# A vision tower with soft experts: the combine of one group of images and the attention of the next as one stage, and the first expert's hidden tiles in two column parts

**Profile.** The page is one execution under the profiler, slowest core; times in us unless marked ns, Lnnn a source line. Parts: engine busy times, 40 slices in busy tenths (PEclk is TensorE's granted clock), DMA queues, the critical chain, the costliest instruction groups (busy, mean ns, idle before and its releaser), DMA issues.

```text
span 1418.3 us, 24292 instructions
## 1 busy us (share of the span) xinstructions
PE 1319.1 (93%) x8077; PEld 1130.7 (80%) x8077; DVE 955.8 (67%) x1871; ACT 821.7 (58%) x1643; POOL 393.2 (28%) x315
## 2 busy tenths in 40 slices
PE   5878989999998889999999898999999798999998
PEld 4767658898897658888898666888889665888888
DVE  6667767677757776778767675877784776443433
ACT  3145876665535776556544677566553588555552
POOL 0002124444301114445400213354510212444420
PEclk9889999999999999999999999999999999999999
DMA  4000014343200003434300003433400001333310
GB/s 156 23 1 1 1 50 137 125 129 111 72 31 1 1 30 126 128 114 130 96 8 24 0 1 109 133 118 115 128 22 31 1 0 53 108 92 100 98 40 31
DMA packets 90384, 94.80 MB, mean 67 GB/s; under 512 B 6804, under 2 KB 82120, under 8 KB 90312
## 3 DMA queue, kind: packets, MB, share of 16 engines
q1 hardware_dynamic: 90312, 93.90, 21.6%
HBM read 86.03 MB, written 4.21 MB: 64 GB/s over the span
## 4 chain that ended last, share of the span: by engine, by line
PE 83%; DVE 9%; ACT 4%; issue 2%; SPq 1%; DMA 1%; DVEq 0%; ACTq 0%
PE ps L488 24%; PE ps L490 23%; PE ps L489 23%; PE ps L493 7%; PE ps L703 6%; PE ps L507 2%; DVE dT L1536 1%; ACT dT L1022 1%; ACT d L860 0%; DVE sm L1429 0%; DVE mx L1431 0%; DVE v_lo L1205 0%; DVE xT_lo L1205 0%; DVE slot_lo L1546 0%; DVE yT_lo L1205 0%
## 5 line engine op out<-in xcount | busy, mean ns | idle before, releaser
L488 PE MATMUL ps<-w_hi,hT_lo 128*128 128x256 f32 x1024 | 293.0, 286 | 0.7
L490 PE MATMUL ps<-w_hi,hT_hi 128*128 128x256 f32 x1024 | 289.5, 283 | 0.0
L489 PE MATMUL ps<-w_lo,hT_hi 128*128 128x256 f32 x1024 | 289.1, 282 | 0.0
L1050 ACT ACTIVATE ps<-ps,b1T 128x512 f32<-128x512 f32 x256 | 167.9, 656 | 130.1 <-PE ps L490 129.9
L439 POOL TENSOR_TENSOR w_lo<-w_in,w_hi 128x512 fp32r<-128x512 f32 x128 | 165.0, 1290 | 252.7 <-ACT w_hi L860 252.6
L444 POOL TENSOR_TENSOR w_lo<-w_in,w_hi 128x512 fp32r<-128x512 f32 x128 | 165.9, 1296 | 241.6 <-DVE w_hi L1560 241.6
L1205 DVE TENSOR_TENSOR hT_lo<-ps,hT_hi 128x512 fp32r<-128x512 f32 x256 | 173.9, 687 | 78.4 <-ACT hT_hi L860 69.6
L488 PEld LDWEIGHTS ps<-w_hi,hT_lo 128*128 128x128 f32 x1024 | 195.2, 191 | 22.1 <-DVE eo_f L1567 11.1
L488 PE MATMUL ps<-slot_hi,w_lo 128*128 (+1 forms) x512 | 204.5, 399 | 2.6 <-DVE slot_lo L1546 2.6
L489 PEld LDWEIGHTS ps<-w_lo,hT_hi 128*128 128x128 f32 x1024 | 195.3, 191 | 9.7
L490 PE MATMUL ps<-slot_hi,w_hi 128*128 (+1 forms) x512 | 201.9, 394 | 0.0
(11 more groups left out here) (272 smaller groups left out, 2619.0 us busy)
## 6 DMA issues: line engine op xcount, KB each, us to landing
w_in<-in_L_ffn_w_dram SPq DMA_DIRECT2D x256, 256.0 KB, 2.8
xrow<-in_x_dram SPq DMA_DIRECT2D x14, 768.0 KB, 4.8
b_b<-in_L_ffn_b_dram SPq DMA_DIRECT2D x32, 128.0 KB, 3.0
out_dram<-hres SPq DMA_DIRECT2D x16, 256.0 KB, 2.0
gray<-gray SPq DMA_DIRECT2D x28, 112.0 KB, 2.3
x_p<-in_x_dram SPq DMA_DIRECT2D x2, 768.0 KB, 4.8
sn_n<-n_L_ffn_slot_embeds_dram SPq DMA_DIRECT2D x1, 1024.0 KB, 9.2
gray<-gray SPq DMA_DIRECT2D x28, 15.0 KB, 2.1
```

The lines of the kernel that those rows point to most:

```text
L488: nc.tensor.matmul(o, w_lo, x_hi, start=first, stop=False, skip_group_check=shared)
L489: nc.tensor.matmul(o, w_hi, x_lo, start=False, stop=False, skip_group_check=shared)
L490: return nc.tensor.matmul(o, w_hi, x_hi, start=False, stop=last, skip_group_check=shared)
L1050: nc.scalar.activation(bank(k), bank(k), ACT.Gelu, bias=b1T[:, bass.ds(e * J + j, 1)])\
```

**Starting point.**

- time, median of 3: 1418.27 us (1416.65 to 1418.51)
- profiled execution, its own time: 1420.2 us
- its span: 1418.3 us
- granted TensorE clock, mean: 0.98
- TensorE busy: 1319.1 us (93%)
- VectorE busy: 955.8 us (67%)
- ScalarE busy: 821.7 us (58%)
- GpSimd busy: 393.2 us (28%)

**Reference program.**

```python
gray  = einsum('bchw,c->bhw', x, w)                      # 16 images, 256 rows of 256
h     = (|scharr_x * gray| + |scharr_y * gray|) / 2      # 256 tokens of 256 channels
h     = concat([cls_tok, h], axis=1)                     # 257 tokens
# attention on the layer-normed tokens, h + attn
s     = (a WQ^T)(a WK^T)^T * D**-0.5                     # a = layernorm(h)
attn  = softmax(where(tril(s) == 0, -inf, s)) (a WV^T)
h     = h + attn
# eight experts with 128 slots each, h + out
xn    = rmsnorm(layernorm(h)); sn = rmsnorm(slot_embeds)
logits   = einsum('bnd,esd->bnes', xn, sn)
dispatch = softmax(logits, axis=1)                       # over the tokens
combine  = softmax(logits.reshape(b, n, e*s), axis=-1)   # over all slots
slots = einsum('bnd,bnes->besd', xn, dispatch)
hid   = gelu(slots w1[e] + b1[e])                        # 256 -> 1024
eo    = hid w2[e] + b2[e]                                # 1024 -> 256
out   = h + einsum('bmd,bnm->bnd', eo, combine)
```

**Patch.** Between two groups the combine of the old group and the attention of the new one become one stage: each engine's program interleaves their steps, with PSUM banks shared anew. The combine then has one set of transposed weights and one output bank in place of two, and the result goes to tiles of its own before the store. The attention's first steps move ahead of the last expert's end. The attention of the first group and the combine of the last keep their order. Logits of the first two images are held in the space of later combine weights. The first three hidden tiles of the first expert are computed for three images (384 columns), and later for the fourth (128 columns). On ScalarE the rounding of the first expert's weights moves ahead in the dispatch.

```diff
                 ("csumc", [P, 1], f32), ("cexpT", [P, E], f32))
-        xhat, xT_hi, xT_lo, g_hi, g_lo, v_hi, v_lo, masked, sm, prob, pT_hi, pT_lo, base = phase(
+        xhat, xT_hi, xT_lo, _, g_hi, g_lo, v_hi, v_lo, masked, sm, oT, base, fcls = phase(
             ("xhat", [P, 2, R, D], f32), ("xT_hi", [P, 2, C, NT], f32r), ("xT_lo", [P, 2, C, NT], f32r),
+            ("comb_hi", [P, E, NT], f32),
             ("g_hi", [P, C, NQ], f32r), ("g_lo", [P, C, NQ], f32r),
             ("v_hi", [P, 2, R, D], f32r), ("v_lo", [P, 2, R, D], f32r),
-            ("masked", [P, R, NT], f32), ("sm", [P, R, NT], f32), ("prob", [P, 2, R, NT], f32),
-            ("pT_hi", [P, R, NQ], f32r), ("pT_lo", [P, R, NQ], f32r), ("base", [P, R, D], f32))
+            ("masked", [P, R, NT], f32), ("sm", [P, R, NT], f32),
+            ("oT", [P, 2, C, NT], f32), ("base", [P, R, D], f32), ("fcls", [G, D], f32))
 
...
 
-        _, cT_hi0, cT_hi1, cT_lo1, oT, fcls, _, cT_lo0 = phase(
-            ("next_x", [P, 2, R * D + 2 * C * NT], f32),
-            ("cT_hi0", [P, E, NT], f32r), ("cT_hi1", [P, E, NT], f32r), ("cT_lo1", [P, E, NT], f32r),
-            ("oT", [P, 2, C, NT], f32), ("fcls", [G, D], f32), ("gap", [P, 696], f32), ("cT_lo0", [P, E, NT], f32r))
+        _, cT_hi0, _, cT_lo0 = phase(
+            ("next_x", [P, 2, R * D + 2 * C * NT], f32), ("cT_hi0", [P, E, NT], f32r),
+            ("next_g", [P, 6112], f32), ("cT_lo0", [P, E, NT], f32r))
+        cT_hi1, _, cT_lo1 = phase(
+            ("cT_hi1", [P, E, NT], f32r), ("hi_gap", [P, 3088], f32), ("cT_lo1", [P, E, NT], f32r))
         cT_hi, cT_lo = (cT_hi0, cT_hi1), (cT_lo0, cT_lo1)
...
+        def xT_bank(b, comb):
+            if comb:
+                return bank(1) if b == 1 else bank(0)
+            return bank(0) if b % 2 == 0 else bank(7)
+
+        def pT_bank(b, comb):
+            if comb:
+                return bank(0) if b < G - 1 else bank(3)
+            return bank(5)
+
+        def av_bank(b, comb):
+            return bank(1) if comb and b < G - 1 else bank(6)
+
+        def cT_bank(b, k, attn):
+            return bank(5 + k % 2) if attn and b >= 1 else bank(k)
+
+        def outT_bank(c, attn):
+            return bank(7) if attn else bank(4 + c)
+
+        def fin_bank(attn):
+            return bank(7) if attn else bank(6)
+
+        def fcls_bank(attn):
+            return ps[0:G, 512 * 4:512 * 4 + D] if attn else ps[0:G, 512 * 7:512 * 7 + D]
+
+        def logits_sb(b):
+            return cexp[:, b + 2, :, :] if b < 2 else lsb[:, b - 2, :, :]
 
 
...
@@ -716,6 +770,25 @@
                             c == 0, c == C - 1)
                 m.then_inc(hidden_ready, 1)
 
+            def hidden_three(g, j):
+
+                if j % 2 == 0:
+                    pe.wait_ge(w1_split, g * E * (J // 2) + j // 2 + 3)
+                k, jj = j // 2, slice(j % 2 * P, (j % 2 + 1) * P)
+                for c in range(C):
+                    s = slice(c * W, c * W + W - P)
+                    mm3(bank(j)[:, 0:W - P], w1_hi[:, k, c, jj], w1_lo[:, k, c, jj],
+                        slot_hi[:, 0, s], slot_lo[:, 0, s], c == 0, False, shared=True)
+
+            def hidden_fourth(g, j):
+
+                k, jj = j // 2, slice(j % 2 * P, (j % 2 + 1) * P)
+                for c in range(C):
+                    s = slice(c * W + W - P, (c + 1) * W)
+                    m = mm3(bank(j)[:, W - P:W], w1_hi[:, k, c, jj], w1_lo[:, k, c, jj],
+                            slot_hi[:, 0, s], slot_lo[:, 0, s], False, c == C - 1, shared=True)
+                m.then_inc(hidden_ready, 1)
+
             def expert_out(g, e, j):
                 t = (g * E + e) * J + j
                 k = j % RING
...
+            def comb_out(g, b, c, attn):
+                n, k = g * G + b, 0 if attn else b % 2
+                if c == 0:
+                    pe.wait_ge(cT_split, (n + 1) * E // 2)
+                if c == 0 and b == 0:
+                    pe.wait_ge(ccls_copied, g + 1)
                     pe.wait_ge(eo_split, (g + 1) * E - 1)
-                if b == 1:
-                    pe.wait_ge(ccls_copied, g * 2 + 2)
-                if b >= 1:
+                if c == 0 and b == 1 and not attn:
+                    pe.wait_ge(ccls_copied, g + 2)
+                if not attn and b >= 1:
                     pe.wait_ge(outT_copied, n * C)
-                for c in range(C):
-                    for e in range(E):
-                        if b == 0 and c == 0 and e == E - 1:
-                            pe.wait_ge(eo_split, (g + 1) * E)
-                        o = b * D + c * P
-                        m = mm3(bank(4 + c)[:, 0:NT], slot_hi[:, e, o:o + P], slot_lo[:, e, o:o + P],
-                                cT_hi[b % 2][:, e, :], cT_lo[b % 2][:, e, :], e == 0, e == E - 1)
-                    m.then_inc(outT_ready, 1)
-
-            def comb_fin(g, b):
+                if attn and c == 1:
+                    pe.wait_ge(outT_copied, n * C + 1)
+                if attn and c == 0 and b >= 1:
+                    pe.wait_ge(fin_done, n)
+                for e in range(E):
+                    if b == 0 and c == 0 and e == E - 1:
+                        pe.wait_ge(eo_split, (g + 1) * E)
+                    o = b * D + c * P
+                    m = mm3(outT_bank(c, attn)[:, 0:NT], slot_hi[:, e, o:o + P], slot_lo[:, e, o:o + P],
+                            cT_hi[k][:, e, :], cT_lo[k][:, e, :], e == 0, e == E - 1)
+                m.then_inc(outT_ready, 1)
...
+            def comb_attention(g, prev):
+
+                attn_xT(g, 0, prev)
+                attn_xT(g, 1, prev)
+                comb_out(prev, 0, 0, True)
+                attn_g(g, 0, True)
+                comb_out(prev, 0, 1, True)
+                attn_scores(g, 0)
+                comb_cT(prev, 1, 0, True)
+                comb_cT(prev, 1, 1, True)
+                attn_v(g, 0)
+                comb_cT(prev, 1, 2, True)
+                comb_cT(prev, 1, 3, True)
+                attn_g(g, 1, True)
+                comb_fin(prev, 0, True)
+                attn_pT(g, 0, True)
+                comb_out(prev, 1, 0, True)
+                attn_xT(g, 2, prev)
+                attn_scores(g, 1)
+                attn_out(g, 0, True)
+                attn_v(g, 1)
+                comb_out(prev, 1, 1, True)
+                attn_pT(g, 1, True)
+                attn_g(g, 2, True)
+                comb_fin(prev, 1, True)
+                comb_cT(prev, 2, 0, True)
+                comb_cT(prev, 2, 1, True)
+                attn_xT(g, 3, prev)
+                attn_scores(g, 2)
+                comb_cT(prev, 2, 2, True)
+                comb_cT(prev, 2, 3, True)
+                attn_out(g, 1, True)
+                attn_v(g, 2)
+                attn_pT(g, 2, True)
+                attn_g(g, 3, True)
+                comb_out(prev, 2, 0, True)
+                attn_scores(g, 3)
+                attn_v(g, 3)
+                comb_out(prev, 2, 1, True)
+                comb_cT(prev, 3, 0, True)
+                comb_cT(prev, 3, 1, True)
+                comb_fin(prev, 2, True)
+                attn_out(g, 2, True)
+                disp_yT(g, 0)
+                attn_pT(g, 3, True)
+                comb_cT(prev, 3, 2, True)
+                comb_cT(prev, 3, 3, True)
+                disp_logits(g, 0)
+                comb_out(prev, 3, 0, True)
+                disp_logits(g, 1)
+                comb_out(prev, 3, 1, True)
+                disp_lT(g, 0)
+                comb_fcls(prev, True)
+                disp_yT(g, 1)
...
+                    if i == IT - 2:
+                        pe.wait_ge(slots_split, (g * IT + IT - 3) * C)
+                        pe.wait_ge(lsb_ready, (g + 1) * IT * R)
+                        hidden_three(g, 0)
+                        hidden_three(g, 1)
                     disp_slots(g, i)
                     if i % 2 and i + 3 < IT:
                         disp_yT(g, (i + 3) // 2)
@@ -813,13 +967,12 @@
                         disp_logits(g, i + 3)
 
 
+                pe.wait_ge(dT_exp, (g + 1) * IT * 2)
+                hidden_three(g, 2)
                 pe.wait_ge(slots_split, (g * IT + IT - 1) * C)
-                pe.wait_ge(dT_exp, (g + 1) * IT * 2)
-                hidden(g, 0, 0)
-                hidden(g, 0, 1)
+                for j in range(AHEAD):
+                    hidden_fourth(g, j)
                 disp_slots(g, IT - 1)
-                for j in range(2, AHEAD):
-                    hidden(g, 0, j)
                 with pe.Fori(0, E - 1) as e:
...
@@ -834,23 +987,21 @@
                         hidden(g, E - 1, j + AHEAD)
                     expert_out(g, E - 1, j)
                     if j >= RING:
-                        comb_cT(g, 0, j - RING)
-
-                for b in range(G):
-                    for k in range(E // 2):
-                        if b < G - 1:
-                            comb_cT(g, b + 1, k)
-                    comb_out(g, b)
-                    if b >= 1:
```

(257 more changed lines are left out.)

369 lines of the change are left out of this document (198 added, 171 removed).

**Effect.** The edit saved 1.2% of the run time.

The changed kernel takes 1402.15 us (median of 4 runs, 1398.83 to 1404.51) against 1418.1 us: a ratio of 0.9876, 95% interval 0.9861 to 0.9892, so 16 us less. A second measurement gave 1402.1 against 1422.23 us, ratio 0.985 (0.9819 to 0.9882).

What follows compares the result with a forecast made beforehand. TensorE was taken to bound the kernel around the change, losing time to short VectorE waits and a reduced clock. 1418 us less 22 (three seams) and 6 (dispatch, four groups) gave 1390 us, range 1376 to 1408.

Steps and rivals of the forecast that it cites:

- the forecast side: Whole kernel: faster by over 0.2%, chance 0.90; within 0.04, slower 0.06.
- the seams: Between groups, old combine into next attention: matmuls fill each other's waits, 7.5 us a seam, 22 us for three.
- the sum: Whole kernel: 1418 us less 22 for the seams and 6 for the work ahead of the first expert, 1390 us.
- the dispatch: Ahead of the first expert: split tiles and earlier rounding fill 3.8 us of waits, 1.5 us net a group, 6 in all.
- the last combine: After the last group: stays as it was, as does the first attention; no gain counted.
- The seam's mechanism: In a seam: combine matmuls go into attention's waits and the reverse, keeping TensorE busy enough for the clock to stay up.
- two thirds of the 11.4 us: Per seam: 8.0 us idle and 3.4 us of clock are the most available; 7.5 us counted on.
- waits in turn: In the seams: interleaved steps wait for ScalarE and VectorE, some 24 by 0.8 us, 19 us lost, 1442 us; slower chance 0.06.
- the 0.8 estimated: First expert's split tiles: 18 more matmuls a group, 0.045 us more each, 0.8 us cost.

Runs made afterwards that it cites:

- the split alone: The kernel before with only the first expert's tiles split and weight rounding moved ahead on ScalarE, combine and attention apart; 1409.92 us against 1420.01, ratio 0.9932.

**Why the prediction was right on the whole, and which terms were off.**

The time lay in the range and on the forecast side: 1402 us, where 1390 was called likeliest. The gain was 16 us instead of 28. Part of the fit is luck, as errors cancel: the seams gave 7.5 us less than forecast and the experts took back 6.7 us that the sum did not have, while the dispatch gave 3.7 us more and the last combine 1.3 us that the sum did not have either. Without these two the time would have stood near 1407 us, just inside the range that ended at 1408.

- **Main cause: two independent gains less one give-back.** In a trace of the changed kernel, the three seams (from the last expert's end to the next group's first slot product) got 14.5 us shorter (86.0 to 81.1 us each), the four dispatch stretches (from there to the first expert's output) 9.7 us (66.14 to 63.7 each), and the experts 6.7 us longer. With the tiles split and the weight rounding moved, but combine and attention apart, the dispatch got this gain (63.7) and the kernel took 0.9932 of the time before; with the joined stage alone the seams got theirs (81.2) and it took 0.9943; with both, 0.9876.
- **The seam's mechanism was right, its size was not.** I counted on two thirds of the 11.4 us of idle time and half clock in a seam, 7.5 us; the joined stage gave 4.75. The step that failed is that the interleaving would fill the waits. A new wait stood in it: the output of the second image's combine uses the PSUM bank from which VectorE had yet to take the first image's final sum, and VectorE did three low-part subtractions first once the sum's input was ready. TensorE idled 2.96 us, and its clock then went to half for some 3.4 us. With that sum taken earlier on both engines, and nothing else changed, two of the three seams took 77.4 us, 8.5 less than before, the third 78.75, and the kernel 1389.8 us. I had named waits in turn as the way to a slower kernel, of 1442 us (a sum that left out the 6 us of the dispatch); one such wait in a seam, with the half clock behind it, cost 3.8 of those 8.5 us.
- **The clock.** In the seam of before the granted clock averaged 0.96, with the clock at 0.50 (1.2 of 2.4 GHz) behind waits of 1.41 and 2.24 us; after the change 0.98, with the half clock behind the 2.96 us wait; without that wait 1.00 in two of three seams. The Trainium skill, "TensorE: Matmul & The Clock Gate", section "What's actually happening", states these two levels and that activity lifts the throttle; the traces agree (0.50 behind waits, back at 1.00 while TensorE runs without gaps). A wait does not always bring the clock down. With only the new group's normalising moved, the wait of 2.96 us stayed in all three seams, and in one of them the clock stayed at 1.00: that seam took 79.4 us, the others 80.9. With the sum taken earlier, the clock fell in one seam of three behind a wait of 1.76 us that all three have. What decides it is not shown.
- **The dispatch gave more than forecast,** 2.4 us a group and not 1.5: of the 3.8 us that TensorE waited there, all but 0.66 us went. Moving two weight roundings on ScalarE ahead of the last exponentials took 1.18 us by itself (a dispatch of 64.96 us with this alone). The split took another 1.23, although its parts cost 0.175 + 0.11 us against 0.235 for a whole matmul, 0.05 us more in each of 18, 0.9 us, near the 0.8 estimated (with 0.10 for the 128 columns, where the trace has 0.11).
- **What the sum lacked: the last combine.** It was to stay as it was, and got 1.1 to 1.3 us shorter with the joined stage (from 38.0 to 36.9 and 36.7 us; 36.7 with that half alone). VectorE's program now has most of the first image's transposed weights ahead of the last expert's sum, and TensorE's wait for their low parts fell from 1.6 to 0.3 us; this is read from the wait and was not tried by itself.
- **What the sum lacked: the experts.** They were taken as untouched and got 1.5 to 3.6 us longer in the three groups with a successor. The larger steady part is the new group's normalising, put into the last expert on VectorE: 1.3 us, present with the joined stage alone (180.12 us against 178.78) and gone when those instructions were moved behind the expert's last low part (178.87 to 179.02), with no seam longer for it. The rest, 0.1 to 2.2 us, comes and goes. ScalarE waits up to 4.8 us in the first expert for the next image to land, in a buffer that is free only when the last slots are done. With whole tiles it waits 3.1 to 3.8 us, and TensorE does not run dry meanwhile. With the split TensorE reaches the point sooner: where ScalarE's wait was 2.7 to 2.9 us the experts lost at most 0.9 us by it, where it was 4.4 to 4.8 us they lost 1.7 to 2.2 (180.81 us with the split alone). That the image's load is the cause is read from the waits and was not tried by moving it.

**What to carry to other kernels.**

When two stages are interleaved by hand, look for the shared PSUM bank whose release sits behind other work in the reader's fixed order: here one step moved on two engines was worth 3.8 us in two of three seams, beside 4.75 for all the joining, without taking any work away. Work put into a stretch that was full costs there, also on an engine that is not the bottleneck on average. And when a stage is made to start sooner, ask which transfer still starts at the old event.

**What was not expected of the hardware.**

A VectorE instruction can be held by GpSimd. The normalising instruction of 128x256 float32 in SBUF takes 0.40 us, and 1.41 us when it starts at 376.03 us beside a GpSimd subtraction that runs from 375.99 for 1.30 us: it ends just behind it. So it goes in each of the three seams of both traces of the changed kernel (1.40 to 1.41 us). A VectorE subtraction that reads PSUM (hT_lo, 128x512) is not held: it takes up to 0.69 us with GpSimd at work and without. The Trainium skill, "GPSIMD Engine Reference", section "1. Specifications", states that GpSimd's SBUF interfaces are shared with VectorE, with contention for VectorE instructions in a 2-port mode or with two SBUF inputs; the traces agree as to the normalising, with 1.0 us lost in one instruction, and do not show the mode that it ran in.

The setup up to the first attention matmul, the same steps in all kernels, ended between 86.0 and 90.4 us in the traces; its granted clock from 40 to 86 us was 0.86 in the first trace of the changed kernel and 0.81 in the second. Differences of 4 us between single executions of this kernel say nothing; the stretches do, as the dispatch repeats to 0.3 us in one kernel, and a seam to 0.3 us unless its clock differs, which moved one by 1.0 to 1.6 us.
